# Landmark products of an attention layer as 64-row products of one head, paired across the halves of the array's rows

### What is the reference?

```python
qkv = x @ w_qkv
q, k, v = jnp.split(qkv, 3, axis=-1)
q, k, v = (split_heads(q) * scale, split_heads(k), split_heads(v))
q_l = q.reshape(b, H, M, l, DH).sum(axis=3) / l
k_l = k.reshape(b, H, M, l, DH).sum(axis=3) / l
sim1 = jnp.einsum('bhid,bhjd->bhij', q, k_l)
sim2 = jnp.einsum('bhid,bhjd->bhij', q_l, k_l)
sim3 = jnp.einsum('bhid,bhjd->bhij', q_l, k)
attn1 = jax.nn.softmax(sim1, axis=-1)
attn2 = jax.nn.softmax(sim2, axis=-1)
attn3 = jax.nn.softmax(sim3, axis=-1)
attn2_inv = moore_penrose_inverse(attn2)      # 6 rounds of 64 x 64 products per head
out = attn1 @ attn2_inv @ (attn3 @ v)
```

### Which lines change?

Each product now takes one head: 64 rows of the weights, and the head's own 64x64 block of the diagonal operand. Two blocks had 8 products of 128 rows and 128 moving columns, and now have 16 products of 64 rows and 64 moving columns; the stationary operand keeps its 128 columns. Two blocks are filled together. Within a turn neighbours alternate between the banks and between the halves of the rows; between the two turns TensorE waits until both banks' products of the first turn are done, and the second turn has the halves exchanged.

```diff
         names = (...
-                 "probs1_done", "max3_done", "rcp3_done", "bias_added", "hi_done", "t1_done")
+                 "probs1_done", "max3_done", "rcp3_done", "bias_added", "hi_done", "t1_done", "heads_done")
...
+                heads_waited = 0
...
                     for name, weight, diag in (("u", la.wqT, kl_diag), ("g", la.wkT, ql_diag)):
-                        for k in range(4):
-                            data = begin(it, name, k)
-                            for j in range(HH):
-                                pair = k % 2 * HH + j
-                                last = nc.tensor.matmul(data[:, j * P:(j + 1) * P], weight[:, pair, k // 2 * P:(k // 2 + 1) * P],
-                                                        diag[:, pair, :], start=True, stop=True)
-                            last.then_inc(fills.filled(name, k), 1)
-                            if (name, k) == ("u", 1):
+                        for c in range(CT):
+                            data = [begin(it, name, 2 * c + q) for q in range(2)]
+                            for turn in range(2):
+                                for j in range(HH):
+                                    for q in range(2):
+                                        h = halves[q ^ turn]
+                                        last = nc.tensor.matmul(data[q][:, j * P + h.start:j * P + h.stop], weight[h, q * HH + j, c * P:(c + 1) * P],
+                                                                diag[h, q * HH + j, h], start=True, stop=True)
+                                        if j == HH - 1:
+                                            last.then_inc(fills.filled(name, 2 * c + q) if turn else s["heads_done"], 1)
+                                if turn == 0:
+                                    heads_waited += 2
+                                    pe.wait_ge(s["heads_done"], heads_waited)
+                            if (name, c) == ("u", 0):
                                 if it == 0:
                                     mark(0)
                                 mark(1)
```

More of the change, by code:

```diff
@@ L1007, in convolve @@
                     last.then_inc(fills.filled("c", j), 1)
+                heads_waited = 0
                 def batch(it, last, mark):
+                    nonlocal heads_waited
                     if it:
```

### What does the profiler show before the change?

How to read it: one execution, slowest core, us unless ns; L and a number is a source line. 1 busy time by engine, 2 the same in 40 slices (tenths; PEclk the granted TensorE clock), 3 DMA queues, 4 the chain that set the end, 5 groups by cost and what they waited for, 6 DMA issues and landing times. The chain is left out here.

```text
span 2422.5 us, 49703 instructions
## 1 busy us (share of the span) xinstructions
PE 2175.9 (90%) x19750; PEld 1775.6 (73%) x19750; DVE 1457.2 (60%) x3308; ACT 1028.3 (42%) x1986; POOL 678.8 (28%) x772
## 2 busy tenths in 40 slices
PE   7799999999999998798789965899999978887998
PEld 7688888888888887687589952455555547766998
DVE  2565664746566474588556645566666628874665
ACT  4343433433443343344245521455555544433554
POOL 3210110101011011266512223333333115762222
PEclk8899999999999999899899987999999999998999
DMA  7300000000000001321657755544544326113775
GB/s 237 118 19 10 10 10 10 19 2 19 10 11 10 10 2 30 104 70 53 244 180 229 221 150 101 87 75 79 84 81 81 60 76 211 44 44 114 232 225 138
DMA packets 155903, 212.71 MB, mean 88 GB/s; under 512 B 51656, under 2 KB 140000, under 8 KB 150368
## 3 DMA queue, kind: packets, MB, share of 16 engines
q1 hardware_dynamic: 142140, 191.38, 28.0%
q0 software_dynamic: 12864, 17.38, 4.3%
q10 hardware_dynamic: 672, 0.79, 0.2%
HBM read 141.80 MB, written 67.69 MB: 86 GB/s over the span
## 5 line engine op out<-in xcount | busy, mean ns | idle before, releaser
L2384 DVE TENSOR_REDUCE b_neg_max<-bank 128x1 f32<-128x512 f32 (+2 forms) x384 | 179.0, 507 | 141.9 <-PE bank L2617 139.8
L2507 ACT ACTIVATE b_probsT<-bank 128x512 f32<-128x512 f32 x320 | 183.1, 603 | 185.9 <-PE bank L2617 161.7
L2114 PE MATMUL bank<-e_hT_hi,k_rwkv 128*128 128x256 f32 x1088 | 214.5, 283 | 2.8 <-DVE e_hT_lo L2017 2.8
L2114 PEld LDWEIGHTS bank<-e_hT_hi,k_rwkv 128*128 128x128 f32 x1088 | 176.8, 191 | 3.6 <-DVE e_hT_lo L2017 3.6
L789 POOL TENSOR_TENSOR probs<-probs,rcp 128x512 f32<-128x512 f32 x64 | 66.8, 1044 | 345.8 <-DVE rcp L658 345.8
L2128 PE MATMUL bank<-v_rwkv_hi,e_hidden_hi 128*128 (+1 forms) x544 | 153.6, 282 | 0.0
L2128 PE MATMUL bank<-v_rwkv_hi,e_hidden_lo 128*128 (+1 forms) x544 | 153.5, 282 | 0.0
L2114 PE MATMUL bank<-e_hT_lo,k_rwkv 128*128 128x256 f32 x544 | 152.2, 280 | 0.0
L2128 PE MATMUL bank<-v_rwkv_lo,e_hidden_hi 128*128 (+1 forms) x544 | 152.1, 280 | 0.0
L2075 ACT ACTIVATE e_relu<-bank,k_bias 128x256 f32<-128x256 f32 x272 | 113.2, 468 | 73.3 <-PE bank L2114 64.5
L2617 PE MATMUL bank<-b_k_stacked,b_q_stacked 96*128 96x512 bf16 (+3 forms) x512 | 125.4, 307 | 0.0
(11 more groups left out here) (364 smaller groups left out, 6183.1 us busy)
## 6 DMA issues: line engine op xcount, KB each, us to landing
k_rwkv<-scratch_k SPq DMA_DIRECT2D x32, 2048.0 KB, 7.4
scratch_b_parts<-b_part SPq DMA_DIRECT2D x96, 128.0 KB, 2.4
b_q_stacked<-scratch_b_parts SPq DMA_DIRECT2D x96, 128.0 KB, 4.5
b_k_stacked<-scratch_b_parts SPq DMA_DIRECT2D x96, 128.0 KB, 4.6
e_rows<-scratch_rows SPq DMA_DIRECT2D x34, 258.0 KB, 7.8
scratch_rows<-f_hq SPq DMA_DIRECT2D x16, 516.0 KB, 8.3
x_tokens<-in_x_dram SPq DMA_DIRECT2D x8, 512.0 KB, 8.1
scratch_x_out<-x_tokens SPq DMA_DIRECT2D x8, 512.0 KB, 3.7
```

The lines of the kernel that those rows point to most:

```text
L2114: last = nc.tensor.matmul(data[:, half * ROWS:(half + 1) * ROWS], ff.k_part(i % 2, a)[:, k, at:at + P], hT[b][:, i % 2, k], start=n == 0, ...
L2384: last = nc.vector.tensor_reduce(neg_max[:, half % 2, t, head + e:head + e + 1], data[:, at:at + (t + 1) * P], AX_X, ALU.max, negate=True)
L2507: nc.scalar.activation(probsT[:, ring, u], fl.data("st", pair, u)[:], ACT.Exp, scale=DB ** -0.5).then_inc(fl.released("st", pair, u), 1)
```

### How fast was the old version?

| | |
|---|---|
| time, median of 3 runs | 2420.91 us (2418.86 to 2422.22) |
| profiled execution, its time / span | 2424.76 / 2422.5 us |
| TensorE products, weight loads | 2175.9 us (90%), 1775.6 us (73%) |
| VectorE, ScalarE, GpSimd | 1457.2 us (60%), 1028.3 us (42%), 678.8 us (28%) |
| mean granted TensorE clock | 0.952 of full speed |

### What was predicted before the run?

The prediction took TensorE to bound the stretch, with VectorE close behind. It put 0.6 us for g pairs and 0.3 for u pairs on each of 8 batches, +7 us, hence 2427 us, 80% range 2410 to 2440.

### Did it help?

New time over old: 1.0090, so slower.

The kernel after the change takes 2440.47 us (2438.72 to 2442.07, 4 runs) against 2420.34 us before (2418.86 to 2422.22, 4 runs): 1.0090 times as long, 95% interval 1.0077 to 1.0103, or 20 us more. The prediction had the direction, 2427 us and a range to 2440.

What follows compares the result with a forecast made beforehand.

Steps and rivals of the forecast that it cites:

- two products at once gain nothing here: u and g blocks: if loading sets the pace, 32 instructions take about 1.9 us, against 1.88 for 16 today.
- doubled the distance: u and g products: 64x64 products start about 0.034 us apart; with 128 stationary columns, two halves at once give about twice 0.03.
- the price of a wait: Between the two turns of a pair: four added drains per batch, estimated at 0.3 us each.
- the rival: Row halves overlap as freely as quadrants: pair 1.0 + 0.3 us, 1.1 us per batch saved, 2412 us; faster by over 0.2%: 0.28.
- what of it lies on the path: Per batch: 0.6 us from the g pairs ahead of the third inverse step, 0.3 us from the u pairs; 0.9 us.
- the u pairs' delay: Added time of the u pairs: partly hidden in waits on VectorE, with 0.3 us put on the end.
- all eight batches were taken as equal: Whole kernel: 0.9 us per batch, 8 batches, gives +7 us.

### Why the prediction came out too small

**The main cause.** The kernel became 20 us slower for two reasons. In the first batch TensorE stayed at a granted clock of 0.50 (1.2 GHz) until 134.3 us instead of 110.9 us, and the stretch from the transposes to the first value product, which holds the landmark products, took 28.13 us instead of 17.56: 10.6 us. Of these an estimated 9.0 are the clock's, since the old 128-row products with the new waits took 19.13 us there with the clock rising at 111.5 us. In each of the other seven batches the stretch grew from 12.33 to 13.81 us at full clock: 10.4 us, most of it for the waits between the turns. With the old products put back in the first batch alone, that batch took 17.19 us and the kernel 1.0042 times the time before; with the new products in the first batch alone, it took 28.14 us and the kernel 1.0071 times.

**Right: two products at once gain nothing here.** The prediction said that a pair of blocks would go from 1.88 to 2.2 us: 1.9 for the products, since the load of 128 stationary columns sets the pace, whatever the rows, and 0.3 for a wait. It took 2.24 us. The products of the two halves do start 7 ns apart, but the next two follow 112 ns later, as single products did. With 32 instead of 64 moving columns that distance stayed at 112 ns, and with 128 as well; the 64x64 products of the inverse step, with 64 stationary columns, come in pairs 59 ns apart. The prediction doubled the distance of those for 128 columns. That came true, but the load times that it cited, 192 against 138 ns, are 1.4 to 1, so the factor was partly luck. The Trainium skill has a rule for the load, in "TensorE: Matmul & The Clock Gate", section "LDWEIGHTS (loading the stationary operand)": its time goes with the columns and not with the rows, at columns / 1.2 ns, so an estimate of 107 ns for 128 columns. The distance of 112 ns agrees with that; a load's own record lasts 188 ns. The Trainium skill also gives up to twice the speed for 64 rows, in "TensorEngine Tiling (Array Packing)", section "Theoretical Speedup". This trace has the overlap and none of the gain: one 128-row product of two heads was split into two of one head, with 128 stationary columns to load for each.

**Right: the price of a wait, and the rival's failure.** The prediction's estimate was 0.3 us for each of four waits in a batch. The 128-row products of before, filled in two turns with these waits between them, took 13.62 us per batch instead of 12.33, or 0.32 us per wait. The way in which the kernel would have been faster, with the halves overlapping as freely as 64x64 products do and a pair in 1.3 us, did not happen.

**Wrong in size: what of it lies on the path.** The prediction let the u pairs' delay hide partly in waits on VectorE, and put 0.9 us per batch on the end. Nothing hid: the prediction itself said that TensorE runs this stretch without a gap (12.33 of 12.33 us busy before), which leaves no wait to hide in. The diagonal operand of the batch's third step of the pseudo-inverse was ready 1.75 us before TensorE came to it, and the stretch is TensorE's own order from end to end. The two u pairs cost 0.36 and 0.26 us (not 0.3 together), the g pairs 0.67, and the passages from 128-row to 64-row products and back 0.09 and 0.10 us: the products ahead of the first u pair took 1.02 us instead of 0.93, and the inverse step behind the last g pair 1.81 instead of 1.71. Together 1.48 us per batch. With 128-row products and the waits, both passages kept their old lengths. The Trainium skill says in "TensorEngine Tiling (Array Packing)", section "Key Properties", that a change of the tiling mode drains TensorE. The two passages, 0.09 and 0.10 us longer, agree with it.

**Wrong: all eight batches were taken as equal.** The sum was 8 times one batch at full clock and had no term for the clock. Without the late rise the loss would have been an estimated 12 us (8 x 1.48), inside the predicted range; the other 9 us or so are the missing term. The trace before showed that the first batch was another case, 17.56 us at a mean granted clock of 0.84, and that the clock rose at 110.9 us, right behind the first u products (107.08 to 110.70). The change replaces just these products. Two things could have held the clock down, the waits or the products, and the runs tell them apart: with the waits and 128-row products it rose at 111.5 us; with the 64-row pairs it stayed low until 134.3 us; with the same pairs, the same waits and 128 moving columns in place of 64 it rose at 109.3 us. So what held it down here is the shorter stream of the new products, 64 moving columns instead of 128, and neither the waits nor the 64 rows as such. The busy time of the profile doesn't show the difference: from 114.63 to 130.14 us, in 64-row products of u and g and two inverse steps, TensorE was busy for 15.22 of 15.51 us and the clock stayed at 0.50. The Trainium skill says in "TensorE: Matmul & The Clock Gate", section "Part 1: The HAM clock gate", that the clock is throttled by default and activity releases it. The traces agree in that the clock rose while TensorE was at work in all seven kernels; those 15.22 us of busy records did not raise it.

**What stays open.** The part of the program behind the first layer takes 1463 to 1472 us in the traces of these kernels, with short falls of the clock of its own, and 5.5 us less after the change than before (1463.3 and 1468.9); that difference was not followed. Each kernel has a single trace: the clock rose late in all three kernels that give the first batch 64-row products of 32 or 64 moving columns, and early in the four others. What in the shorter stream keeps the clock low is not shown. A kernel that keeps the 64-row pairs without a wait between the turns was not tried.

### What carries over to other kernels?

Before splitting a product to run its halves together, look at which part sets its pace. Here starts were 112 ns apart with 32, 64 and 128 moving columns, and 59 ns with half of the stationary columns: the load set the pace. Halving rows and stream while the stationary columns stayed gained nothing, and each wait between the two turns cost 0.32 us. Don't multiply one batch's price by the number of batches: look for the batch in which the granted clock rises, and ask whether the change touches the work that raises it. Here that one batch lost 10.6 us, about 9 of them to the clock, as much as the seven others lost together (10.4 us).

### What did the runs show of the hardware that was not expected?

- The granted clock went by more than the busy records. With products of 64 rows and 64 moving columns, two at once, it stayed at 0.50 for the 28 us of the first batch's stretch; with 128 moving columns in the same products it rose at 109.3 us, in a stretch that began at 104.83.
- With 32 moving columns, the clock also fell from 1.00 to 0.50 in the middle of the layer, for 3.4 us behind the g pairs of the batches numbered 2, 4, 6 and 7, with TensorE busy throughout (3.40 of 3.40 us in batch 2). This is one run. With 64 columns the clock did not fall there once it was up.
- A load of 64 rows and 128 columns (188 ns) takes as long as one of 128 rows (192 ns), and with 128 moving columns the pairs of products are still 112 ns apart, so it hides behind the stream of its own half. With 64 columns to load, pairs of 64x64 products come every 59 ns.
